# One-hot matrices of a two-layer graph network kept in device memory between its two edge stages

## The diff under test

The attention stage now stores the plain one-hot matrices of each step to a new tensor `hot_d` (256 KB a step, 104 steps), issued by SyncE between its row loads. The geometric stage loads them, four buffers deep, and ScalarE multiplies each by `rz` with an activation; VectorE's four instructions for this are gone. ScalarE scales the messages and the one-hot matrices of step s-1 in the pass of step s; TensorE and VectorE aggregate step s-2 in it instead of step s-1. The message buffers are three, and so are those of `en`; `rz` has two. GpSimd's gather waits for VectorE's last read of the rows instead of ScalarE's message.

```diff
         s_ch = sem("a_ch")
         s_w = sem("a_w")
         s_fac = sem("a_fac")
+        s_kept = [sem(f"a_kept{b}") for b in range(2)]
         block = ctx.enter_context(nc.Block())
         LINKS, CHAIN = 5, 18
+        KEEP = LAG + R
         (XS, FWD, BWD, ENDS, FIRST, REACH, BACK, LEFT, RIGHT, MINE, DROP, OVER, DIAG, CC, FWD_L, BWD_R, TOP, LESS
          ) = range(1, CHAIN + 1)
 
...
 
         @block.sync
         def _(sp):
-            for s in range(STEPS):
-                if s >= R:
-                    sp.wait_ge(s_ht, s - R + 1)
-                sp.dma_start(rowb[s % R][:, :], m.rows_d[s:s + 1, :].to_broadcast([128, 2 * W])
-                             ).then_inc(s_row[s % R], 16)
+            for s in range(STEPS + KEEP):
+                if s < STEPS:
+                    if s >= R:
+                        sp.wait_ge(s_ht, s - R + 1)
+                    sp.dma_start(rowb[s % R][:, :], m.rows_d[s:s + 1, :].to_broadcast([128, 2 * W])
+                                 ).then_inc(s_row[s % R], 16)
+                v = s - KEEP
+                if v >= 0:
+                    sp.wait_ge(s_hot, v + 1)
+                    sp.dma_start(m.hot_d[v], hot[v % 2]).then_inc(s_kept[v % 2], 16)
+            for b in range(2):
+                sp.wait_ge(s_kept[b], 16 * len(range(b, STEPS, 2)))
 
         @block.scalar
         def _(act):
...
             def one_hot(s):
                 if s >= 2:
                     dve.wait_ge(s_mm, U * (s - 1))
+                    dve.wait_ge(s_kept[s % 2], 16 * (s // 2))
                 dve.tensor_tensor(hot[s % 2][:, :, :], m.iota[:, None, 0:P].to_broadcast([EP, U, P]),
                                   m.rec[:, s * U:s * U + U, R_LO:R_LO + 1].to_broadcast([EP, U, P]), ALU.is_equal
                                   ).then_inc(s_hot, 1)
...
     MW = D
     R = 4
     AHEAD = 2
+    RH = 4
+    RM = 3
+    BEHIND = 2
     with ExitStack() as ctx:
         sem = Sems(nc, ctx)
 
...
         nm = [sb(f"g_nm{b}", [EP, U]) for b in range(2)]
         ex = [sb(f"g_ex{b}", [EP, U, 64]) for b in range(2)]
         z = [sb(f"g_z{b}", [EP, U]) for b in range(2)]
-        en = [sb(f"g_en{b}", [EP, U]) for b in range(2)]
-        rz = sb("g_rz", [EP, U])
+        en = [sb(f"g_en{r}", [EP, U]) for r in range(3)]
+        rz = [sb(f"g_rz{b}", [EP, U]) for b in range(2)]
         t1 = sb("g_t1", [EP, U, 64])
         vec = [sb(f"g_vec{b}", [EP, U, 192]) for b in range(2)]
-        hot = [sb(f"g_hot{b}", [EP, U, P]) for b in range(2)]
-        msg = [sb(f"g_msg{b}", [EP, U, MW]) for b in range(2)]
+        hot = [sb(f"g_hot{r}", [EP, U, P]) for r in range(RH)]
+        msg = [sb(f"g_msg{r}", [EP, U, MW]) for r in range(RM)]
         xr = sb("g_xr", [EP, U, 64, 3])
         ps_t = ctx.enter_context(nc.psum_tensor("g_pst", [128, U, EP], F32))
         ps_h = ctx.enter_context(nc.psum_tensor("g_psh", [64, U, EP], F32))
...
         ps_a = [ctx.enter_context(nc.psum_tensor(f"g_psa{k}", [P, 2, MW], F32)) for k in range(2)]
         s_x = [sem(f"g_x_{r}") for r in range(R)]
         s_go = sem("g_go")
+        s_hot = [sem(f"g_hot_{r}") for r in range(RH)]
         s_xr = sem("g_xr")
         s_y = sem("g_y")
         s_tr = sem("g_tr")
...
         def _(pool):
             def gather(s, r):
                 if s >= R:
-                    pool.wait_ge(s_xm, s - R + 1)
+                    pool.wait_ge(s_vec, s - R + 1)
                     pool.sem_inc(s_go, 1)
                 for u in range(U):
                     pool.indirect_dma_start(out=rows[r][:, u, 64:576], out_offset=None, in_=m.h_d[:, :],
...
             for s in range(STEPS):
                 gather(s, s % R)
 
+        @block.sync
+        def _(sp):
+            for s in range(STEPS):
+                if s >= RH:
+                    sp.wait_ge(s_prod, 2 * (s - RH) + 2)
+                sp.dma_start(hot[s % RH][:, :, :], m.hot_d[s]).then_inc(s_hot[s % RH], 16)
+
         @block.scalar
         def _(act):
             def turned(s, b):
...
                 act.wait_ge(s_nm, s + 1)
                 if s >= 2:
                     act.wait_ge(s_msg, s - 1)
-                act.activation(en[b][:, :], nm[b][:, :], ACT.Exp)
+                if s >= 3:
+                    act.wait_ge(s_xm, s - 2)
+                act.activation(en[s % 3][:, :], nm[b][:, :], ACT.Exp)
                 for u in range(U):
                     act.activation(ex[b][:, u, :], ps_o[b][:, u, 128:192], ACT.Exp, bias=nm[b][:, u:u + 1],
                                    accum_out=z[b][:, u:u + 1])
...
 
             def scaled(s, b):
                 act.wait_ge(s_vec, s + 1)
-                if s >= 2:
-                    act.wait_ge(s_prod, 2 * s - 2)
+                if s >= RM:
+                    act.wait_ge(s_prod, 2 * (s - RM) + 2)
                 for u in range(U):
-                    last = act.activation(msg[b][:, u, 64:256], vec[b][:, u, :], ACT.Copy, scale=en[b][:, u:u + 1])
+                    act.activation(msg[s % RM][:, u, 64:256], vec[b][:, u, :], ACT.Copy, scale=en[s % 3][:, u:u + 1])
+                h = hot[s % RH]
+                act.wait_ge(s_hot[s % RH], 16 * (s // RH) + 16)
+                act.wait_ge(s_rz, 2 * s + 2)
+                for u in range(U):
+                    last = act.activation(h[:, u, :], h[:, u, :], ACT.Copy, scale=rz[b][:, u:u + 1])
                 last.then_inc(s_xm, 1)
 
             turned(0, 0)
...
                 exps(s, b)
                 if s + 1 < STEPS:
                     relu(s + 1, 1 - b)
-                scaled(s, b)
+                if s:
+                    scaled(s - 1, 1 - b)
+            scaled(STEPS - 1, (STEPS - 1) % 2)
 
         @block.tensor
         def _(pe):
...
                                      skip_group_check=True)
                 last.then_inc(s_out, 1)
 
-            def aggregate(s, b, k):
+            def aggregate(s, k):
                 if k == 0:
                     pe.wait_ge(s_msg, s + 1)
                     pe.wait_ge(s_xm, s + 1)
                 pe.wait_ge(s_sum, s * U + 2 * k + 2)
                 for u in (2 * k, 2 * k + 1):
-                    last = pe.matmul(ps_a[k][:, u % 2, :], hot[b][:, u, :], msg[b][:, u, :], start=True, stop=True)
+                    last = pe.matmul(ps_a[k][:, u % 2, :], hot[s % RH][:, u, :], msg[s % RM][:, u, :], start=True, stop=True)
                 last.then_inc(s_prod, 1)
 
             turn(0, 0)
             hidden(0, 0)
             out(0, 0)
-            for s in range(STEPS + 1):
+            for s in range(STEPS + BEHIND):
                 b = s % 2
                 if s + 1 < STEPS:
                     turn(s + 1, (s + 1) % R)
-                if s:
-                    aggregate(s - 1, 1 - b, 0)
+                if s >= BEHIND:
+                    aggregate(s - BEHIND, 0)
                 if s + 1 < STEPS:
                     hidden(s + 1, 1 - b)
-                if s:
-                    aggregate(s - 1, 1 - b, 1)
+                if s >= BEHIND:
+                    aggregate(s - BEHIND, 1)
                 if s + 1 < STEPS:
                     out(s + 1, 1 - b)
 
...
 
             def step(s, r):
                 b = r % 2
-                last = s == STEPS
-                tiles = node_tiles_of(nc, m, s - 1, ENGINE.DVE) if s else None
+                last = s >= STEPS
+                tiles = node_tiles_of(nc, m, s - BEHIND, ENGINE.DVE) if s >= BEHIND else None
 
                 def add(u):
                     if tiles is not None:
-                        addition(s - 1, u, tiles[u])
+                        addition(s - BEHIND, u, tiles[u])
 
                 if not last:
                     largest(s, b)
...
                                       ps_o[b][:, :, 64:128, None].to_broadcast([EP, U, 64, 3]),
                                       m.unit[:, ds(s * U, U), None, :].to_broadcast([EP, U, 64, 3]), ALU.mult
                                       ).then_inc(s_o01, 1)
-                    if s:
-                        dve.wait_ge(s_msg, s)
-                    dve.scalar_tensor_tensor(rz[:, :], en[b][:, :], 192.0, z[b][:, :], ALU.mult, ALU.add
+                    dve.scalar_tensor_tensor(rz[b][:, :], en[s % 3][:, :], 192.0, z[b][:, :], ALU.mult, ALU.add
                                              ).then_inc(s_rz, 1)
                 add(2)
                 if not last:
...
                     dve.tensor_tensor(vec[b][:, :, :], vec[b][:, :, :], rows[r][:, :, 320:512], ALU.add
                                       ).then_inc(s_vec, 1)
                     dve.wait_ge(s_rz, 2 * s + 1)
-                    dve.reciprocal(rz[:, :], rz[:, :]).then_inc(s_rz, 1)
+                    dve.reciprocal(rz[b][:, :], rz[b][:, :]).then_inc(s_rz, 1)
                 add(3)
                 if not last:
                     dve.tensor_tensor(t1[:, :, :], t1[:, :, :], ps_o[b][:, :, 0:64], ALU.add).then_inc(s_t1, 1)
-                    if s >= 2:
-                        dve.wait_ge(s_prod, 2 * s - 2)
```

(11 more changed lines are left out.)

## The program it belongs to

```python
def _L0_gnn_ref(...):                       # attention stage: 4 heads of 64
    ...
    src, dst = (edge_index[0], edge_index[1])
    rel = rel_w[edge_relations]
    mod_k = K[src] + 0.2 * rel[:, None, :]
    scores = jnp.einsum('ehd,ehd->eh', Q[dst], mod_k) / D ** 0.5
    ...                                     # softmax over the edges of one dst
    agg = jax.ops.segment_sum(w[:, :, None] * V[src], dst, num_segments=N)
    ...

def _L1_gnn_ref(...):                       # geometric stage
    def _forward(atom_feature, edge_vector, weights, edge_index):
        ...
        s0, s1 = _lin(x0[src], x1[src], ls0, ls1)
        h0, h1 = _fctp(s0, s1, sh1, t1_00, t1_11, t1_01, t1_10)
        h0, h1 = _lin(h0, h1, lh0, lh1)
        sc = jax.nn.leaky_relu(h0) @ lsc * INV_MUL
        full = jnp.concatenate([sc, jnp.zeros((sc.shape[0], 3 * MUL), sc.dtype)], axis=-1)
        act = jax.nn.softmax(full, axis=-1)
        o0, o1 = _fctp(h0, h1, sh1, t2_00, t2_11, t2_01, t2_10)
        tp2_flat = jnp.concatenate([o0, o1.reshape(o1.shape[0], 3 * MUL)], axis=-1)
        msgs = act * tp2_flat
        agg = jax.ops.segment_sum(msgs, dst, num_segments=atom_feature.shape[0])
        return atom_feature + agg
```

## Baseline

| | |
|---|---|
| time, median of 3 (lowest to highest) | 3343.25 us (3339.63 to 3352.94) |
| profiled execution | 3334.64 us, span 3332.9 us |
| busy, whole span | PE 2510.8 us, DVE 2331.0, ACT 1278.3, POOL 1484.8 |
| HBM | 331.55 MB read, 34.00 MB written |

### Its profile

One profiled execution on the slowest core, in us unless ns is written; L12 is line 12 of the kernel. 1 busy time (PEld: TensorE's weight loads), 2 busy tenths in 40 slices (PEclk: granted clock), 3 DMA queues, 4 the chain that ended last, 5 costly groups with the idle time before them and its releaser, 6 DMA issues. The chain is left out here.

```text
span 3332.9 us, 46607 instructions
## 1 busy us (share of the span) xinstructions
PE 2510.8 (75%) x13323; PEld 1866.1 (56%) x13323; DVE 2331.0 (70%) x5608; ACT 1278.3 (38%) x4689; POOL 1484.8 (45%) x1419
## 2 busy tenths in 40 slices
PE   6666666257777777545984488888888879999997
PEld 3545555135545444233863265555555558799997
DVE  8866666279999999585872499999999962022221
ACT  1000000006666666633110266666666631233332
POOL 0677777356566566040000355545454403344442
PEclk9966666568899999777996699999999969999999
DMA  4323333767666677211000554444444461322223
GB/s 112 79 79 90 90 90 90 48 200 226 196 210 207 201 213 189 57 36 27 1 1 4 160 143 138 140 142 136 143 140 140 114 190 56 85 38 36 39 36 66
DMA packets 257606, 365.59 MB, mean 110 GB/s; under 512 B 115149, under 2 KB 170225, under 8 KB 257038
## 3 DMA queue, kind: packets, MB, share of 16 engines
q0 software_dynamic: 91456, 234.61, 26.0%
q1 hardware_dynamic: 133382, 123.25, 13.6%
q10 hardware_dynamic: 32520, 4.76, 1.4%
HBM read 331.55 MB, written 34.00 MB: 110 GB/s over the span
## 5 line engine op out<-in xcount | busy, mean ns | idle before, releaser
L1648 POOL DMA_INDIRECT g_rows<-h_d,src x416 | 401.2, 964 | 763.5 <-SPq L1595 384.2
L1312 POOL DMA_INDIRECT a_strip<-kv_d,src x416 | 404.4, 972 | 302.3 <-DVE x L1448 128.4
L326 POOL DMA_INDIRECT rec_d<-o_rec_in,o_place x392 | 403.2, 1029 | 212.0 <-issue 116.1
L1336 ACT ACTIVATE x<-a_strip,x 128x64 f32<-128x64 f32 x1664 | 408.4, 334 | 135.1 <-PE a_psv L1381 134.9
L1381 PE MATMUL a_psv<-x 128*125 128x260 f32 x832 | 285.5, 447 | 129.6 <-DVE agg L1478 119.1
L1730 PE MATMUL g_psa<-g_msg,g_hot 128*125 128x256 f32 x832 | 253.1, 430 | 119.5 <-DVE g_msg L1826 119.5
L1730 PEld LDWEIGHTS g_psa<-g_msg,g_hot 128*125 128x125 f32 x832 | 148.5, 199 | 257.7 <-DVE g_msg L1826 144.6
L1381 PEld LDWEIGHTS a_psv<-x 128*125 128x125 f32 x832 | 140.6, 201 | 209.1 <-DVE agg L1478 180.5
L410 PE MATMUL o_ps_base<-o_run,o_lo_hot_t 125*128 125x26 f32 x782 | 161.7, 358 | 118.0 <-DVE o_run L540 116.7
L1683 ACT ACTIVATE g_msg<-g_vec,g_en 128x192 f32<-128x192 f32 x416 | 155.1, 443 | 206.2 <-DVE g_vec L1812 206.2
L2599 DVE TENSOR_TENSOR e_w1s<-e_psy,e_room 128x256 f32<-128x256 f32 x56 | 23.8, 425 | 287.1 <-PE e_psy L2802 287.1
(11 more groups left out here) (436 smaller groups left out, 5423.5 us busy)
## 6 DMA issues: line engine op xcount, KB each, us to landing
a_row<-rows_d SPq DMA_DIRECT2D x104, 256.0 KB
o_row<-dst_rows_d SPq DMA_DIRECT2D x98, 256.0 KB, 4.1
o_row_lo<-lo_rows_d SPq DMA_DIRECT2D x98, 128.0 KB, 4.6
e_w<-in_L_ffn_W1p SPq DMA_DIRECT2D x8, 1024.0 KB
e_w<-in_L_ffn_W2p SPq DMA_DIRECT2D x8, 1024.0 KB
a_strip<-kv_d,src POOLq DMA_INDIRECT x416
g_rows<-h_d,src POOLq DMA_INDIRECT x416
rec_d<-o_rec_in,o_place POOLq DMA_INDIRECT x392, 2.3
```

The lines of the kernel that those rows point to most:

```text
L326: pool.indirect_dma_start(out=m.rec_d[:, :], out_offset=bass.IndirectOffsetOnAxis(ap=place[s % RP][:, u:u + 1], axis=0), in_=rec_in[:, U * ...
L1312: pool.indirect_dma_start(out=strip[:, lane.start + u, place:place + 2, :].rearrange("p a d -> p (a d)"), out_offset=None, in_=m.kv_d[:, : ...
L1336: act.activation(msg[b][:, u, h, 0:HD], strip[:, lane.start + u, place, h * HD:(h + 1) * HD], ACT.Copy, scale=w[:, k * U + u, h:h + 1])
L1648: pool.indirect_dma_start(out=rows[r][:, u, 64:576], out_offset=None, in_=m.h_d[:, :], in_offset=bass.IndirectOffsetOnAxis(ap=m.src[:, s * ...
```

## Expected

The prediction took VectorE to bound the geometric stage. It summed 88 us saved there, less 3 us for the added pass and late first gathers and 10 us in the attention stage, to 75 us: 3268 us, range 3235 to 3312.

## On the chip

The edit saved 2.3% of the run time.

| | before | changed |
|---|---|---|
| time, median of 4 (lowest to highest) | 3342.51 us (3339.63 to 3352.94) | 3266.07 us (3258.97 to 3269.55) |
| span of the profiled execution | 3332.9 us | 3267.8 us |

The ratio is 0.9774, with a 95% interval of 0.9754 to 0.9794: the change made the kernel 76 us faster.

What follows compares the result with a forecast made beforehand.

Steps and rivals of the forecast that it cites:

- The sign: Whole kernel: the change makes it faster, chance 0.87, against 0.07 for within 0.5% and 0.06 for slower.
- VectorE bounds the geometric stage: Geometric stage: VectorE is busy for 662.06 of 700 us, more than TensorE at 581.45 and ScalarE at 433.49.
- ScalarE has room for the one-hot matrices: Geometric stage: four added activations bring at most 1.5 us to ScalarE's 4.6 us a step, making about 6.1.
- a saving of 0.85 us: Geometric stage: a step falls to 6.6 us, which over 104 steps saves 88 us.
- TensorE's stretches at a lower clock, and handshakes: Geometric stage: with three engines within 0.3 us, these take part of the gain, so 6.6 us instead of about 6.4.
- the term of 10 us: Attention stage: stores raise the DMA share from 0.65 and SyncE's one-hot waits delay row loads, costing 10 us.
- feared as the next bound: Geometric stage: TensorE at a lower clock or as bound eats the gain; with late row loads, about 3370 us.
- The 3 us of the forecast: Geometric stage: a short added pass at the end and first gathers delayed by hot loads cost about 3 us together.

## Afterwards

### Why the prediction was right, and where its steps were off

The prediction said 3268 us and the kernel took 3266.07. The sign held, and so did the steps that VectorE bounds the geometric stage and that ScalarE has room for the one-hot matrices. But the account of the gain was off in three places: it gave the reordering (aggregates two steps behind, gather buffers released earlier) nothing, it had other reasons for the part of the saving that is lost and put it too small, and it charged 10 us for stores of which no cost is seen. That these came out within 2 us is in part luck.

**The main cause.** VectorE bounds the geometric stage, and the change shortened its pass in two ways, of which the second needs the first. First, the aggregates two steps behind and the earlier release of the gather buffers took away what VectorE waited for: with this reordering alone, VectorE still building the one-hots and no stores or loads of them, the kernel took 3307.9 us, a ratio of 0.9902, and the step fell from 7.56 to 7.23 us. Second, the one-hots left VectorE: that took the rest, from 0.9902 to 0.9774. The delay by a step is what makes the second part possible: with the one-hots on ScalarE but the aggregates one step behind as before, the step was 8.31 us and the kernel 2.3% slower than before, since VectorE's additions then waited 168.1 us for matmuls whose one-hots ScalarE scales last. The prediction had put the whole gain on the one-hots leaving VectorE and gave the reordering none; the reordering made 33 of the 76 us.

**The size of the gain in the geometric stage.** The prediction set out from 7.45 us a step (54 steps in 400 us make 7.41, and the whole stage has 7.56), took 1.02 us from VectorE, gave 0.17 back, and expected a saving of 0.85 us, or 88 us in all. Measured were 0.68 us and 69.6 us. The step that failed is its reason for the part given back: TensorE's stretches at a lower clock, and handshakes. TensorE's granted clock did not fall under the fuller load; in the stage it was 0.95 before and 0.99 after, so close to the full 2.4 GHz. By the mean distances between VectorE's instructions, 1.02 us of one-hots went, 0.34 and 0.24 us came back by the two causes below, and 0.22 us of waits for older matmuls went by the reordering, which the prediction did not count: 0.66 us together, of the 0.67 by which these distances shrank in sum.

- VectorE's own gaps that the one-hots had covered, 0.34 us a step. The message product (`g_msg`) waits for `g_t`, the sum it is made from, on the same engine. Before, 1.02 us of one-hots stood between them. Now it stands right behind, and start to start they are 0.516 us apart, where an instruction of that size without a wait follows after 0.331 us. The next maximum follows the message after 0.493 us instead of 0.334. With `g_t` moved ahead of one addition both gaps closed, to 0.333 and 0.349 us. The maximum does not wait for the message, so why it comes later behind a message that itself had to wait is not shown. The Trainium skill, page "Perfetto Trace Analysis", section "DVE / Act Engine Instruction", has an instruction's semaphore update go out once its last write is acknowledged, at the end that the profile shows. In the changed kernel `g_t` ran from 2306.82 for 0.41 us, to 2307.23, and the message started at 2307.33, so the trace agrees.
- The ring of gather buffers, 0.24 us a step: from `g_nm` (the negated maximum) to `g_xr` (the first product with the gathered rows) it is 0.449 us instead of 0.210. With four buffers the gather for a step starts when VectorE has summed `g_vec`, its last read of the rows, of four steps before, and its rows must have landed when VectorE makes `g_xr` from them two passes later. Worked out from the timeline of the changed kernel as means over 92 steps, from one `g_vec` sum to the one two passes later: 0.80 us to the first gather's start, 5.04 us to issue four, 3.29 us from the last one's end to `g_xr`, 4.66 us from there to the end of `g_vec`, together 13.79 us or 6.89 a step. With four buffers these parts make two passes whatever sets the pace, so the sum alone proves nothing; the waits and the fifth buffer do. The issue takes 4.67 us at the least, and `g_xr` never started less than 2.48 us after it. The shortest of each part, 0.78, 4.67, 2.48 and 4.61 us, would make 6.3 us a step, so the ring binds in those passes in which the issue or the rows take longer. VectorE waited 57 times for rows, 29.9 us in all. With a fifth buffer `g_xr` starts 8.9 us after the last issue, VectorE's waits for rows are gone, and the step falls from 6.88 to 6.59 us, the kernel to 3244.6 us.

The lead that a gather has, in these two lines of GpSimd's queue of the changed kernel: it ends its last issue of one step and starts the next step's first 2.10 us later, on VectorE's word.

```profile
2304.25 0.94 POOL L1662 DMA_INDIRECT g_rows<-h_d,src  x1 [0.30 <-issue]
2307.29 0.95 POOL L1662 DMA_INDIRECT g_rows<-h_d,src  x1 [2.10 <-DVE g_vec L1840]
```

So GpSimd is not short of time; it starts too late. The profile's rows of the gathers end before the data are in: in the changed kernel VectorE used the rows of a step 2.48 us or more after the end of the last one. The Trainium skill says of such gathers (page "Perfetto Trace Analysis", section "DMA Instruction — SWDGE (GPSIMD)") that the profiler's end is "when the last DSP finishes generating descriptors", and the trace agrees. The Trainium skill's page "DMA: Bandwidth & Descriptors", section "Anatomy of one DMA — SWDGE (gpsimd) path", fits a fixed 2.0 us plus the bytes over 436 GB/s; for a gather of 128 rows of 2 KB that makes an estimate of 2.6 us. The trace has at least 3.4 us from the last gather's start to the first use (0.94 of issue and 2.48 behind it), and the measurement decides.

What shows that the ring and not VectorE set the pace: `g_t` moved ahead took 0.33 us a step out of VectorE's gaps, but the kernel took 3268.2 us, as slow as without it, and its waits for rows rose from 29.9 to 57.0 us. With the fifth buffer as well the same edit gave 38 us, and the kernel took 3206.9 us. The hot loads had little part in it: with them left out, but for the first four, the kernel took 3263.5 us and VectorE still waited 23.2 us for rows.

**The DMA load.** The prediction held the 256 KB a step to fit, and in the geometric stage they did, at a DMA share of 0.62. For the attention stage it put 10 us on the stores and on the later row loads. Measured were 2.8 us, from 635.3 to 638.1 us, at a share of 0.82 after 0.71. But the kernel with the reordering alone, which has no stores, took 638.7 us for the same stretch, and the changed kernel without the loads in the geometric stage, which has the stores, took 635.3:

```profile
695.40:1334.10 638.70, 491.11 (x3286) 317.06 (x3286) 614.22 (x1082) 372.97 (x1571) 398.94 (x410) 0.87 0.71 210
693.60:1328.90 635.30, 485.13 (x3286) 312.79 (x3286) 613.78 (x1083) 372.96 (x1571) 398.31 (x410) 0.88 0.82 247
```

So the 2.8 us lie within the differences between executions with the stores and without, and no cost of the stores is seen; the term of 10 us failed. That SyncE's row loads are held back costs VectorE no wait: its waits for other engines in front of the row comparison `a_ht` are 3.9 us before and after.

**ScalarE and TensorE.** The prediction had ScalarE's step at 6.1 us at most. It is busy for 601.08 us in 103 steps, 5.8 us a step, each new activation 401 ns long but 1.27 us for four. The room was there. TensorE, feared as the next bound, was not: with five buffers and the earlier `g_t` the step went down to 6.27 us, with TensorE busy for 622.14 of 646.10 us, VectorE for 635.49 and ScalarE for 608.23. There the three are level.

**The sum.** 88 - 3 - 10 made 75 us; the spans of the profiled executions show 69.6 us in the geometric stage, 2.8 us given back in the attention stage and 4.2 us behind the last message (659.5 before, 663.7 after). This is 65.1 us with 2.5 us won elsewhere, against 76 us between the medians. The 3 us of the forecast were for the added pass at the end and for late first gathers, but the 4.2 us are not shown to be theirs: counted in the same way, the kernel with the aggregates one step behind has 664.3 us, and the one with five buffers and the earlier `g_t` 659.9. That the total came within 2 us of the forecast is in part luck: the gain of the geometric stage was put 18 us too high and the cost in the attention stage 7 us too high. The rest is the spread of the executions: the profiled one of the kernel before ran 8 us under its median while that of the changed kernel ran 3.5 us over.

The earlier release of the gather buffers was not tried by itself. Before, the first gather of a step started 2.31 us after the `g_vec` sum, and afterwards 0.80 us. By the loop above, 1.5 us more would make a step of (13.8 + 1.5) / 2 = 7.6 us with the mean of each part, and of (12.5 + 1.5) / 2 = 7.0 us with the shortest of each. Both are estimates; against the 6.88 us measured they say that this one line of the change would carry between 0.1 and 0.7 us a step. How the 33 us of the reordering divide between it and the two-step delay stays open.

### What to carry to other kernels

When work leaves the bounding engine, look at what stood in its shadow: an instruction on the same engine that waits for another one in front of the removed work, and a ring of buffers that was just long enough for the old step. Work out the loop of each ring (release, issue, landing, use) against the new step before you count the whole saving. An edit that changes nothing, as the earlier `g_t` did here with four buffers, may be worth 38 us once the ring is lengthened, so try it again after each new bound has been lifted. And price a delay that makes a move possible by a run of its own: here, together with the earlier release of the gather buffers, it gave 33 us, and the move without it lost 77 us (2.31% of 3341).

### What the runs showed of the hardware

- Two neighbouring VectorE instructions on 256 elements without a wait between them start 0.31 to 0.33 us apart, though each is shown as 0.41 us long; when the second waits for the first, as the message for `g_t`, it is 0.52 us. The wait costs 0.18 us. The maximum behind such a message, which waits for neither, starts 0.49 us after it instead of 0.33 to 0.35.
- A gather from GpSimd after a release by VectorE starts 0.79 us behind it. Issuing four gathers takes 4.7 us at the best and 4.8 to 5.4 us on average, as single ones are shown at 1.6 us instead of 0.95. Their rows were used no less than 2.48 us after the last one's end in the changed kernel, and 2.36 us in the one without the hot loads.
- TensorE at 96% busy (622.14 of 646.10 us) was granted a clock of 1.00 for the stage, where at 85% (659.71 of 778.30 us) it had been 0.95; more steady work did not cost clock here.
